# Turning the probabilities in 32x32 squares on VectorE and moving the squares by DMA instead of transposing on TensorE

**Profile.** How to read it: one execution, slowest core, us unless ns; L and a number is a source line. 1 busy time by engine, 2 the same in 40 slices (tenths; PEclk the granted TensorE clock), 3 DMA queues, 4 the chain that set the end, 5 groups by cost and what they waited for, 6 DMA issues and landing times.

```text
span 675.8 us, 15656 instructions
## 1 busy us (share of the span) xinstructions
PE 629.4 (93%) x4449; PEld 482.9 (71%) x4449; DVE 413.4 (61%) x1066; ACT 448.7 (66%) x1451; POOL 357.1 (53%) x470
## 2 busy tenths in 40 slices
PE   4999999989999999987669999999999999998976
PEld 3777677778767777776657777677787767776965
DVE  5566666635766666636636666666357666665355
ACT  3778778754787878734337878778357787877243
POOL 4365665671466566543514665665525666565321
PEclk9999999999999999999889999999999999999988
DMA  7011111131111111121001111112211111111001
GB/s 249 16 49 31 31 33 44 31 96 31 32 33 44 34 31 32 49 93 64 2 19 32 32 47 31 31 34 66 58 48 33 31 31 45 34 31 32 2 0 32
DMA packets 44316, 28.61 MB, mean 42 GB/s; under 512 B 2608, under 2 KB 42544, under 8 KB 44272
## 3 DMA queue, kind: packets, MB, share of 16 engines
q1 hardware_dynamic: 43008, 27.27, 13.5%
q10 hardware_dynamic: 1184, 0.41, 0.2%
q0 software_dynamic: 80, 0.39, 0.2%
HBM read 10.76 MB, written 0.52 MB: 17 GB/s over the span
## 4 chain that ended last, share of the span: by engine, by line
PE 85%; DVE 7%; issue 4%; ACT 3%; DMA 1%; DVEq 0%; ACTq 0%
PE work L501 18%; PE score L474 18%; PE work L486 17%; PE score L602 8%; PE work L402 7%; PE work L404 6%; PE work L403 6%; PE score L663 3%; ACT probs L733 2%; DVE newton L871 1%; DVE rstd L863 1%; PE score L410 1%; DVE heads_t L1018 1%; DVE x_sb L906 1%; DVE stats L846 1%
## 5 line engine op out<-in xcount | busy, mean ns | idle before, releaser
L354 POOL TENSOR_TENSOR probs<-probs,inv_sum 128x512 f32<-128x512 f32 x256 | 261.2, 1041 | 191.4 <-DVE inv_sum L937 191.4
L733 ACT ACTIVATE probs<-score,neg_max 128x256 f32<-128x256 f32 x512 | 235.8, 476 | 64.2 <-DVE neg_max L925 64.2
L925 DVE TENSOR_REDUCE neg_max<-score 128x2 f32<-128x512 f32 x256 | 164.8, 684 | 50.1 <-PE score L474 50.1
L501 PE MATMUL work<-probs_t,v_pair 128*64 128x256 f32 x1024 | 137.0, 389 | 6.5
L486 PE MATMUL work<-ident,probs 128*128 128x128 f32 x1024 | 137.0, 276 | 3.2 <-ACT probs_t L740 1.8
L486 PEld LDWEIGHTS work<-ident,probs 128*128 128x128 f32 x1024 | 114.3, 140 | 32.4 <-POOL probs L354 18.6
L474 PE MATMUL score<-keys,queries 64*128 64x256 f32 x1024 | 127.8, 389 | 0.0
L931 DVE COPY probs_t<-work 128x512 f32<-128x512 f32 x128 | 88.5, 691 | 48.6 <-PE work L486 47.9
L474 PEld LDWEIGHTS score<-keys,queries 64*128 64x128 f32 x1024 | 93.6, 186 | 32.2 <-issue 22.2
L740 ACT ACTIVATE probs_t<-work 128x512 f32<-128x512 f32 x128 | 77.3, 604 | 58.1 <-PE work L486 58.1
L501 PEld LDWEIGHTS work<-probs_t,v_pair 128*64 128x64 f32 x1024 | 67.5, 136 | 57.5 <-issue 41.2
(11 more groups left out here) (86 smaller groups left out, 614.2 us busy)
## 6 DMA issues: line engine op xcount, KB each, us to landing
v_pair<-v_sb SPq DMA_DIRECT2D x64, 256.0 KB, 2.7
wq_raw<-in_wq_dram SPq DMA_DIRECT2D x4, 512.0 KB, 5.2
wo_sb<-in_wo_dram SPq DMA_DIRECT2D x4, 512.0 KB, 3.8
wv_raw<-in_wv_self_dram SPq DMA_DIRECT2D x2, 512.0 KB, 5.8
wk_raw<-in_wk_self_dram SPq DMA_DIRECT2D x2, 512.0 KB, 7.5
w_up_raw<-in_w_up_dram SPq DMA_DIRECT2D x2, 512.0 KB, 8.0
wv_raw<-in_wv_cross_dram SPq DMA_DIRECT2D x2, 384.0 KB, 4.7
wk_raw<-in_wk_cross_dram SPq DMA_DIRECT2D x2, 384.0 KB, 6.0
```

The source lines that it names most:

```text
L354: pool.tensor_tensor(probs[:, u], probs[:, u], inv_sum[:, u, :, None].broadcast_to([P, seq_tiles, seq]), ALU.mult).then_inc(normed, 1)
L501: m = nc.tensor.matmul(pv_bank(b)[head, 0:seq], v_pair[:, b * seq_tiles + kt, head], probs_t[:, (2 * b + hh) % 4, kt, :], start=(kt == 0), ...
L733: m = nc.scalar.activation(probs[:, u, s, :], score_bank[u % 4][:, s * seq:(s + 1) * seq], ACT.Exp, bias=neg_max[:, u, s:s + 1], accum_out ...
L925: nc.vector.tensor_reduce(neg_max[:, u, :], score_bank[u % 4][:].rearrange("p (s k) -> p s k", k=seq), AX.X, ALU.max, negate=True).then_in ...
```

**Old kernel.**

- median of 3 executions: 677.88 us (677.66 to 678.94)
- the profiled execution: its time, its span: 677.56 us, 675.8 us
- PE / ACT / DVE / POOL busy: 629.4 / 448.7 / 413.4 / 357.1 us
- chain that ended last: PE 85%, DVE 7%, issue 4%, ACT 3%, DMA 1%
- transposes of probabilities on PE (L486): x1024, 137.0 us busy
- copies of the turned units: DVE (L931), ACT (L740): x128 each, 691 and 604 ns of one
- maxima on DVE (L925), normalising on POOL (L354): x256 each, 684 and 1041 ns of one
- keys' copy on DVE (L920), queries' copy on ACT (L727): x64 each, 681 and 616 ns of one
- mean granted clock of TensorE: 0.987

**Reference program.**

```python
def _attention(x, cond, wq, wk, wv, wo, bo):
    q = (x @ wq).reshape(B, Sq, 16, 64); k = (cond @ wk).reshape(...); v = (cond @ wv).reshape(...)
    attn = softmax(einsum('bqhd,bkhd->bhqk', q, k) * 64 ** -0.5, axis=-1)
    return einsum('bhqk,bkhd->bqhd', attn, v).reshape(B, Sq, 1024) @ wo + bo
h = layernorm(x, g1, b1); x = attention(h, h, ...) + x
h = layernorm(x, g2, b2); x = attention(h, cond, ...) + x
h = layernorm(x, g3, b3); a, gate = split(h @ w_ff1 + b_ff1); x = (a * gelu(gate)) @ w_ff2 + b_ff2 + x
```

**Change tried.** For the first seven of the eight pairs the transposes on TensorE are gone. VectorE turns each normalised unit in 32x32 squares (`turn_in_blocks`, 128x512 in one instruction), and SyncE moves the squares to the partitions where they belong with 16 DMAs a pair, of 32 partitions x 4 KB each (`move_blocks`). They go from blocked_p to moved_p, each with two sides for alternating pairs; weigh reads moved_p and works two pairs behind the scores. The eighth pair is still transposed on TensorE. The keys' copies go from VectorE to ScalarE, except in the first pair; reciprocals are taken for two units at once; the projections use the other two PSUM banks; heads_t takes the place of v_sb, and the last pair's values get a tile of their own.

```diff
-        probs_t = sb("probs_t", [P, 4, seq_tiles, seq])
-
-        heads_t = sb("heads_t", [P, pairs, tokens])
-        hidden_t = heads_t
-        gate = probs_t[:].rearrange("p u k q -> p u (k q)")
+        turn_blocks = 4
+        blocked_p = sb("blocked_p", [P, 2, turn_blocks, units, P])
+        moved_p = sb("moved_p", [P, 2, turn_blocks, units, P])
+        probs_t = blocked_p[:, 1].rearrange("p g u f -> p (g u f)")[:, 0:4 * seq_tiles * seq].rearrange(
+            "p (u k q) -> p u k q", u=4, k=seq_tiles)
+
+        heads_t = v_sb
+        hidden_t = v_sb
+        gate = probs_t.rearrange("p u k q -> p u (k q)")
...
-            def copy_values(L, kind):
+            def attention(L, kind):
 
                 n = att_n(L, kind)
 
-                def copy_half(i, c, weighed):
-                    sp.wait_ge(pv_made, weighed)
+                def copy_half(i, c):
                     at = half_tiles(c)
                     at = slice(at[0], at[-1] + 1)
                     sp.dma_start(v_pair[:, at, :], v_sb[:, at, bass.ds(i * P, P)]).then_inc(v_pair_copied[c], 16)
 
-
-                first = pair_n(L, kind, 0) * batches + 1
+                def move_blocks(i, side):
+
+                    sp.wait_ge(blocked, blocked_n(L, kind, i) + units)
+                    sp.sem_inc(sp_held, 1)
+                    if not isinstance(i, int) or i >= 2:
+                        sp.wait_ge(pv_made, weigh_n(L, kind, i - 2, batches - 1) + 2)
+                        sp.sem_inc(sp_held, 1)
+                    if not isinstance(i, int) or i >= 1:
+                        sp.wait_ge(moved, moved_n(L, kind, i))
+                        sp.sem_inc(sp_held, 1)
+                    for a in range(turn_blocks):
+                        for g in range(turn_blocks):
+                            sp.dma_start(moved_p[g * 32:(g + 1) * 32, side, a],
+                                         blocked_p[a * 32:(a + 1) * 32, side, g]).then_inc(moved, 16)
+
+                def pair_body(i, side):
+                    sp.wait_ge(pv_made, weigh_n(L, kind, i - 1, 1) + 2)
+                    sp.sem_inc(sp_held, 1)
+                    copy_half(i, 0)
+                    move_blocks(i, side)
+                    sp.wait_ge(pv_made, weigh_n(L, kind, i - 1, 3) + 2)
+                    sp.sem_inc(sp_held, 1)
+                    copy_half(i, 1)
+
                 sp.wait_ge(*v_out_by(n, v_chunks // 2 - 1))
-                copy_half(0, 0, first)
+                copy_half(0, 0)
                 sp.wait_ge(*v_out_by(n, v_chunks - 1))
                 sp.wait_ge(*v_out_by(n, v_chunks - 2))
-                copy_half(0, 1, first)
-                with sp.Fori(1, pairs) as i:
-
-                    done = pair_n(L, kind, i) * batches + 1
-                    copy_half(i, 0, done - batches // 2)
-                    copy_half(i, 1, done)
+                copy_half(0, 1)
+                sp.dma_start(v_last[:], v_sb[:, :, bass.ds((pairs - 1) * P, P)]).then_inc(v_last_copied, 16)
+                move_blocks(0, 0)
+                pair_body(1, 1)
+                with sp.Fori(1, pairs // 2 - 1) as m:
+                    pair_body(m * 2, 0)
+                    pair_body(m * 2 + 1, 1)
+                pair_body(pairs - 2, 0)
...
+            def weigh(L, kind, i, b, side):
+
+                if side is None:
+                    if b == 0:
+                        pe.wait_ge(v_last_copied, (att_n(L, kind) + 1) * 16)
+                    pe.wait_ge(*turned_out_by(att_n(L, kind), 2 * b))
+                    pe.wait_ge(*turned_out_by(att_n(L, kind), 2 * b + 1))
+                else:
+                    if b == 0:
+                        pe.wait_ge(moved, moved_n(L, kind, i) + moves)
+                    if b % 2 == 0:
+                        pe.wait_ge(v_pair_copied[b // 2],
+                                   L * (2 * spread_pairs * 16) + ((i + 1) * 16 + ATT[kind] * spread_pairs * 16))
+                pe.wait_ge(heads_out_done, weigh_n(L, kind, i, b) + 1)
+                values = v_last if side is None else v_pair
                 for kt in range(seq_tiles):
                     for hh in range(2):
                         head = slice(hh * head_dim, (hh + 1) * head_dim)
+                        u = 2 * b + hh
+                        if side is None:
+                            mv = probs_t[:, u % 4, kt, :]
+                        else:
+                            mv = moved_p[:, side, :, u].rearrange(
+                                "p a (s h j) -> p h s a j", s=seq_tiles, h=seq_tiles)[:, kt]
                         m = nc.tensor.matmul(pv_bank(b)[head, 0:seq],
-                                             v_pair[:, b * seq_tiles + kt, head],
-                                             probs_t[:, (2 * b + hh) % 4, kt, :],
+                                             values[:, b * seq_tiles + kt, head], mv,
                                              start=(kt == 0), stop=(kt == seq_tiles - 1))
                 m.then_inc(pv_made, 1)
...
+            def pair_body(L, kind, i, side):
...
+                weighs = not (isinstance(i, int) and i < 2)
+                score(L, kind, i, 0)
+                score(L, kind, i, 1)
+                next_projections(kind, n, 0)
+                if weighs:
+                    weigh(L, kind, i - 2, 0, side)
+                    weigh(L, kind, i - 2, 1, side)
+                score(L, kind, i, 2)
+                score(L, kind, i, 3)
+                next_projections(kind, n, 1)
+                if weighs:
+                    weigh(L, kind, i - 2, 2, side)
+                    weigh(L, kind, i - 2, 3, side)
...
+            def last_body(L, kind, then):
+
+                i = pairs - 1
+                n = pair_n(L, kind, i)
+                score(L, kind, i, 0)
+                score(L, kind, i, 1)
+                next_projections(kind, n, 0)
+                weigh(L, kind, i - 2, 0, 1)
+                weigh(L, kind, i - 2, 1, 1)
+                score(L, kind, i, 2)
+                score(L, kind, i, 3)
+                weigh(L, kind, i - 2, 2, 1)
+                weigh(L, kind, i - 2, 3, 1)
+                for u in range(4):
+                    turn(L, kind, u)
+                weigh(L, kind, i, 0, None)
+                weigh(L, kind, i, 1, None)
+                turn(L, kind, 4)
+                turn(L, kind, 5)
+                weigh(L, kind, i - 1, 0, 0)
+                weigh(L, kind, i - 1, 1, 0)
+                project_out(L, kind, 0, (0,))
+                turn(L, kind, 6)
+                turn(L, kind, 7)
+                weigh(L, kind, i - 1, 2, 0)
+                weigh(L, kind, i - 1, 3, 0)
+                project_out(L, kind, 0, (1,))
+                project_out(L, kind, 0, (2, 3))
+                weigh(L, kind, i, 2, None)
+                weigh(L, kind, i, 3, None)
...
+            def keys_out(n, c, from_bank):
+
+                act.wait_ge(qk_made, n * 4 + (2 * c + 3))
+                nc.scalar.activation(keys_sb[:, half_cols(c % 2)], from_bank[:], ACT.Copy).then_inc(k_out, 1)
...
+            def turn_in_blocks(L, kind, i, u, side):
+
+                if u == 0 and not (isinstance(i, int) and i < 2):
+                    dve.wait_ge(moved, moved_n(L, kind, i - 1))
+                dve.wait_ge(normed, pair_n(L, kind, i) * units + (u + 1))
+                nc.vector.transpose(blocked_p[:, side, :, u, :],
+                                    probs[:, u].rearrange("p s (h g i) -> p g s h i", h=seq_tiles, g=turn_blocks)
+                                    ).then_inc(blocked, 1)
...
+            def second_half(L, kind, i, side):
...
                 maxima(n, 4)
                 maxima(n, 5)
-                turned_out(n, 0)
+                turn_in_blocks(L, kind, i, 0, side)
                 maxima(n, 6)
+                turn_in_blocks(L, kind, i, 1, side)
                 maxima(n, 7)
                 invert(n, 4)
-                invert(n, 5)
-                turned_out(n, 2)
-                if has_next:
-                    keys_out(n, 2, proj_bank(1))
+                turn_in_blocks(L, kind, i, 2, side)
+                turn_in_blocks(L, kind, i, 3, side)
                 invert(n, 6)
...
+            def first_half(L, kind, i, side):
+
+                n = pair_n(L, kind, i)
+                maxima(n, 0)
+                maxima(n, 1)
+                turn_in_blocks(L, kind, i - 1, 4, 1 - side)
+                maxima(n, 2)
+                turn_in_blocks(L, kind, i - 1, 5, 1 - side)
+                maxima(n, 3)
+                invert(n, 0)
+                turn_in_blocks(L, kind, i - 1, 6, 1 - side)
+                turn_in_blocks(L, kind, i - 1, 7, 1 - side)
+                invert(n, 2)
```

More of the change, by code:

```diff
@@ L98, in transformer_kernel @@
         v_pair = sb("v_pair", [P, tiles, P])
+        v_last = sb("v_last", [P, tiles, P])
         neg_max = sb("neg_max", [P, units, seq_tiles])
@@ L159, in ln_n, with turned_out_by, weigh_n, blocked_n @@
```

(193 more changed lines are left out.)

157 lines of the change are left out of this document (27 added, 130 removed).

**Outcome.** Slower: a run takes 12.0% more time than it did.

The changed kernel takes 760.17 us (median of 4; 756.87 to 762.49) against 678.21 us: 1.120 times as long, 95% interval 1.115 to 1.126. The prediction was 651 us, with a range up to 688.

What follows compares the result with a forecast made beforehand. The move was to bound the loop at 13.5 us a body. Of 101 us saved on TensorE over 28 bodies, twenty bodies give back 44 and other bodies 30, leaving about 27 off 678.21: 651 us, between 617 and 688.

Steps and rivals of the forecast that it cites:

- TensorE's load falls and VectorE keeps pace: Loop over the pairs: TensorE falls from 14.9 to 11.3 us a body, saving 101 us; VectorE needs some 11.3 us.
- the move is the new limit: Loop over the pairs: moving 2.1 MB a pair, between two weighings, sets the pace, at 13.5 us a body.
- The size of the ring: Move of a pair plus next weighing: 12.2 us at best, taken as 13.5 us a body.
- The sum: The prediction's reckoning: 101 us saved, less 44 us for waiting bodies and 30 us for others, leaves about 27 us.
- the move: DMA of a pair's squares: 2.1 MB plus half of v_pair in 7.9 us, the last landing about 2 us more.
- The low rate of 32 partitions: Moves of squares: blocks of 32 partitions hardly reach about 300 GB/s, so 13.5 us in place of 12.2.
- the weighing: TensorE's step after all 16 DMAs of a pair have landed: 2.3 us of the 12.2 us cycle.
- The number of cycles: Loop over the pairs: twenty bodies take 13.5 us instead of 11.3, giving back 44 us.
- a lump of 30 us for the others: Each of four attentions: second body idles some 4.5 us, first and last lose about 3; 30 us in all.
- The way named to end slower: Moves of squares: blocks at 200 GB/s or less make the cycle 16 us or more, the time about 700 us.

**Why the prediction was wrong.**

**The main cause.** The change put a serial ring in place of TensorE's work. A pair's move could be issued only after two batches of the weighing of the pair before, and the next weighing needed the whole move: weighing, copy of the values, 16 issues, landing, 16.8 us a pair in the first attention and 17.2 in the mean of all, where a body had taken 14.9. There are six such steps in an attention, 24 in all, which makes some 55 of the 82 us lost; most of the rest lies before the first move and behind the last one of each attention (64.6 us in the first, where the old kernel took 58.4 beside six bodies). The move is 12 us of a step, and has two limits of the same size: each of the 16 DMAs took 0.63 us of SyncE's queue (10.1 us), and blocks of 32 partitions moved at about 200 GB/s. With the same bytes in four DMAs of 32 partitions the kernel took 766.0 us, in sixteen of 128 partitions 748.1, in four of 128 partitions 609.1, where before it took 678 and with the change as it stands 760.2. Only the four of 128 partitions have neither limit (that kernel leaves the squares on their partitions, so it shows the cost and is no remedy).

**That TensorE's load falls and VectorE keeps pace: right.** A turn took 684 ns where 0.69 us was assumed. VectorE's work came to 10.2 us in a turn of the ring, where 11.3 was reckoned; the rows of before add up to 10.8. With the move made cheap (four DMAs of 128 partitions) the moves of the first attention began 11.85 us apart, where 11.3 us a body was reckoned for TensorE.

**That the move is the new limit, started by one weighing and awaited by the next: right.** The chain that ended last in the changed kernel spends 34% of the span on issuing the squares, 9% on their landing and 14% on the weighing, and TensorE waited 111.2 us for the squares, 28 times.

**The size of the ring: wrong, the term that was mis-sized.** The sum took 300 GB/s from the queue's row of before, got 12.2 us for move and weighing and allowed 13.5; measured were 16.8 to 17.5. Three terms were short:
- the move. The sum gave 7.9 us for the bytes (half of v_pair among them) and 2 for the landing; measured were 9.5 us from the first issue to the last and 2.4 to the landing of that one, 12 us for the squares alone. The sum had no term at all for issuing 16 DMAs, though the trace before showed the copies of v_pair, 256 KB each, at 616 ns of the queue (the 128 KB of a move take 592). The low rate of 32 partitions was foreseen in words, with only 1.3 us for it.
- the weighing. TensorE stood still for mostly 3.5 to 5 us before it, the granted clock fell to the 1.2 GHz level in most cycles, and it took up to 3.68 us and not 2.3. Idle transposes in the wait brought it back to 1.95 us in most cycles and the kernel to 735.1 us. That TensorE, once it waits, also works more slowly was in no sentence.
- the copy of v_pair and the queue's own steps between weighing and first issue: 1.4 us.

**The number of cycles: wrong.** The sum let 20 bodies wait, five in each attention, with a lump of 30 us for the others. All seven moves of an attention stand in the ring and make six steps, 24 in all, with one more wait behind the last move; the weighing waited 28 times. From the first copy of v_pair of one attention to that of the next, the first attention took 165.4 us (22.66 to 188.07), 147.8 before (23.39 to 171.23): 21.4 us to the first move, six steps of 16.8, and 43.2 from the last move on. Even with steps of 13.5 us that makes 145.6, a gain of 2 us an attention and not of 7.

**The way named to end slower was the one that came, at too low a price.** It put 700 us on blocks moving at 200 GB/s or less. The rate came (198 GB/s for the squares, 204 in four DMAs of 32 partitions), but the issues alone would have held the move up as long, and with 24 steps of some 17 us, the low clock in them, the time was 760. That a slower ring was named is to the prediction's credit; its 16 us rest on one of the two limits and not on the other.

**What part the order on the queue has.** In one cycle of the changed kernel VectorE had turned the last squares of a pair by 89.3 us, the move before landed at 90.1, and the first DMA was issued only at 95.5, because the queue waited for a weighing in order to copy the values first. With the moves issued ahead of that wait the kernel took 700.9 us, and a step 14.4 to 14.8 us in the mean of an attention, no more than a body before. It still does not fall below the time of before, since the stretches before the first move and behind the last one of an attention stay long (65.6 us in the first attention against 58.4). What a second issuing queue would give together with that order was not tried.

The Trainium skill, page "SBUF — State Buffer", section "Door 1: The DMA port swizzle", says that partitions 0 to 31 reach 8 of 16 DMA ports and gives 218 GB/s as the limit for that. The measured 204 GB/s with 32 partitions against 374 with 128, both with the DMA engines 93% busy, agrees with it; which ports were busy no run here shows. The page "DMA: Bandwidth & Descriptors" of the Trainium skill, section "Issuing engines are not separate DMA queues", calls the sequencer's time to issue a DMA usually small beside the DMA. Here the measurement differs: 0.63 us an issue, 10.1 us of a move of 12.0.

**What to carry to other kernels.**

Price a move by DMA three ways and take the longest: bytes by the rate of its own shape (here 204 GB/s with 32 partitions, 374 with 128), DMAs by the queue's time for each, and the serial ring from the last reader to the next one, with everything that stands before it on the same queue. Count how often the ring turns, not how many loop bodies look alike. An engine that is relieved of work and then waits may also run slower behind each wait.

**What the runs showed of the hardware.**

- The queue's time for a small DMA within SBUF hardly depended on what it carried: a median of 592 ns for 128 KB, 591 ns for 64 KB (32 partitions each) and 601 ns for 128 KB from 128 partitions, with some 40 ns between two. At 512 KB it did: 694 ns from 128 partitions and 1766 ns from 32. Loads of 512 KB from memory took the same queue 350 ns before the change (wq_raw).
- The same squares went at 204 GB/s in four DMAs of 32 partitions and at 374 GB/s in four of 128, in stretches where nothing else moved; first issue to landing took 11.8 and 6.8 us there.
- Of the 28 weighings behind a wait 24 took longer than the 1.95 us of full clock, but not after every wait of the same length: after 3.55 us of standing still one took 1.95 us, and after 3.57 us another took 3.68.
